# The second of two LayerNorms taken from the first one's statistics, and logits with x as the stationary side

**Profiler page.** One profiled execution on the slowest core, in us unless ns is written; L12 is line 12 of the kernel. 1 busy time (PEld: TensorE's weight loads), 2 busy tenths in 40 slices (PEclk: granted clock), 3 DMA queues, 4 the chain that ended last, 5 costly groups with the idle time before them and its releaser, 6 DMA issues.

```text
span 1064.0 us, 19780 instructions
## 1 busy us (share of the span) xinstructions
PE 954.3 (90%) x6654; PEld 776.2 (73%) x6655; DVE 636.3 (60%) x1444; ACT 318.8 (30%) x634; POOL 361.9 (34%) x481
## 2 busy tenths in 40 slices
PE   2789998999999999999999976997999999999996
PEld 2578777778777877877787765997997655555553
DVE  5567776776767777676767644633442545544554
ACT  2234134134233413323342333433442111111110
POOL 4031331331233133133313230561002555665553
PEclk9899999999999999999999988998999999999999
DMA  5121231131221213122121204799212222222221
GB/s 159 31 41 31 81 71 31 41 71 30 53 55 34 65 39 69 30 50 58 30 60 40 61 19 125 189 162 255 74 49 80 78 90 79 84 83 90 79 84 36
DMA packets 67709, 76.72 MB, mean 72 GB/s; under 512 B 9873, under 2 KB 53586, under 8 KB 67666
## 3 DMA queue, kind: packets, MB, share of 16 engines
q1 hardware_dynamic: 59682, 55.64, 21.9%
q0 software_dynamic: 7984, 20.53, 6.7%
HBM read 45.79 MB, written 21.96 MB: 64 GB/s over the span
## 4 chain that ended last, share of the span: by engine, by line
PE 52%; DVE 15%; issue 14%; POOL 11%; ACT 3%; DMA 3%; SPq 1%; DVEq 0%; POOLq 0%; ACTq 0%
PE bank L1178 13%; PE bank L1179 11%; PE bank L1180 11%; PE bank L1223 4%; PE bank L1241 3%; DVE xm L717 3%; PE bank L1464 3%; POOL x2b L484 3%; PE bank L1220 2%; DMA x3t<-scratch_xt 2%; PE bank L1481 1%; DVE z L717 1%; POOL sx L489 1%; POOL hh L489 1%; ACT y2t_x L573 1%
## 5 line engine op out<-in xcount | busy, mean ns | idle before, releaser
L1464 PE MATMUL bank<-ew,qt 128*128 x312 | 140.5, 593 | 0.8 <-ACT qt L672 0.6
L812 DVE TENSOR_TENSOR st<-bank,cs 128x512 f32<-128x512 f32 x128 | 88.2, 690 | 70.7 <-PE bank L1180 69.9
L1464 PEld LDWEIGHTS bank<-ew,qt 128*128 128x128 f32 x312 | 56.2, 190 | 57.3 <-issue 57.3
L1178 PE MATMUL bank<-sx_hi,sgu_hi 128*128 128x256 f32 x256 | 75.7, 296 | 13.3 <-DVE act_x L985 8.4
L440 POOL TENSOR_TENSOR ht_lo<-ht_x,ht_hi 128x512 fp32r<-128x512 f32 x64 | 81.4, 1305 | 0.0
L1178 PE MATMUL bank<-y2t_hi,w_hi 128*128 128x256 f32 x256 | 75.6, 295 | 3.5 <-DVE y2t_lo L853 3.3
L1178 PE MATMUL bank<-w_hi,ht_hi 128*128 128x256 f32 x256 | 78.3, 306 | 0.0
L1481 PEld LDWEIGHTS bank<-ew,st 128*128 128x128 f32 x312 | 59.2, 190 | 25.9 <-issue 19.9
L1481 PE MATMUL bank<-ew,st 128*128 x312 | 73.8, 379 | 1.5 <-DVE st L1111 1.5
L1179 PE MATMUL bank<-sx_hi,sgu_lo 128*128 128x256 f32 x256 | 74.9, 293 | 0.0
L1180 PE MATMUL bank<-sx_lo,sgu_hi 128*128 128x256 f32 x256 | 74.8, 292 | 0.0
(11 more groups left out here) (212 smaller groups left out, 2544.9 us busy)
## 6 DMA issues: line engine op xcount, KB each, us to landing
qx<-q_hl SPq DMA_DIRECT2D x128, 64.0 KB, 2.4
xin<-in_L_attn_inputs SPq DMA_DIRECT2D x16, 256.0 KB, 2.7
xr<-in_L_attn_inputs SPq DMA_DIRECT2D x16, 256.0 KB, 3.3
scratch_hy<-hh SPq DMA_DIRECT2D x16, 256.0 KB, 2.2
scratch_xn<-xm SPq DMA_DIRECT2D x16, 256.0 KB, 2.6
scratch_xt<-x3t SPq DMA_DIRECT2D x16, 256.0 KB, 3.4
x3t<-scratch_xt SPq DMA_DIRECT2D x16, 256.0 KB, 4.9
ew<-in_L_ffn_rt_gate SPq DMA_DIRECT2D x8, 512.0 KB
```

The costliest lines, as they stand in the source:

```text
L812: nc.vector.tensor_tensor(st[j % 4][:, :, :], (S0, S1)[j % 2][:, :].rearrange("p (h n) -> p h n", h=G), causal.rearrange("p (a n) -> p a n ...
L1178: mm(dst, a[0], b[0], start=start, stop=False)
L1464: ins = mm(bank[2 * par + a][:, :], xst[par][:, c, :], w[:, c, :], start=(c == 0), stop=(c == KC - 1))
```

**Old kernel.**

| what | value |
|---|---|
| median of three runs | 1059.0 us |
| the profiled execution: its time, its span | 1065.84 us, 1064.0 us |
| mean granted TensorE clock | 0.978 of full speed |
| PE (matmul) busy | 954.3 us, 90% of the span |
| PEld (weight load) busy | 776.2 us, 73% |
| DVE (VectorE) busy | 636.3 us, 60% |
| POOL (GpSimd) busy | 361.9 us, 34% |
| ACT (ScalarE) busy | 318.8 us, 30% |
| chain that ended last, by engine | PE 52%, DVE 15%, issue 14%, POOL 11% |

**Reference program.**

```python
def _layernorm(x, axis=-1, eps=1e-05):
    m = jnp.mean(x, axis=axis, keepdims=True)
    v = jnp.var(x, axis=axis, keepdims=True)
    return (x - m) / jnp.sqrt(v + eps)

def _L0_attn_ref(inputs, ...):                   # inputs: 4 x 1024 tokens of 256
    x = layer_norm(inputs, ln1_scale, ln1_bias)  # the same with eps 1e-06, then scale and bias
    q, k, v = (jnp.einsum('bsd,dhm->bshm', x, w) for w in (wq, wk, wv))
    attn = performer_causal_attention(q, k, v)   # linear attention, 16 heads of 16
    x = jnp.einsum('bshm,hmd->bsd', attn, wo) + inputs
    y = layer_norm(x, ln2_scale, ln2_bias)
    return x + jax.nn.gelu(y @ w1 + b1) @ w2 + b2

def _L0_ffn_ref(hidden_states, ...):             # 8 experts, one per token, and a shared one
    x = hidden_states.reshape(-1, h)
    logits = x @ gate_w                          # 256 x 8
    ...

x = L0_attn_inputs
x = x + _layernorm(_L0_attn_ref(_layernorm(x), ...))
x = x + _layernorm(_L0_ffn_ref(_layernorm(x), ...))
```

**Change tried.** The variance of an already normalised row follows from the row's own variance v: it is v / (v + 1e-5). So both factors, 1/sqrt(v + eps) for xn and the one for z straight from the input, are taken in one pair of GpSimd operations on 2x2 values per partition instead of 2; a constant (1 + 1e-6)^-0.5 goes into ln1's scale, once. z is computed from the input ahead of xn, and the second statistics are gone. The logits take x3t as the stationary side and the gate's weights (8 columns) as the moving side, come out with tokens on the partitions, and stand where the transpositions stood, behind the first half of w2.

```diff
+EPS_Z = EPS_OUTER * EPS_INNER / (1 + EPS_INNER)
...
-            pool.wait_ge(s_["small_c"], 3)
+            pool.wait_ge(s_["small_c"], 5)
...
+            def rsqrt_x(k):
+
+                var = lns["x"][1][:, :, 1].rearrange("p (a u) -> p a u", a=1).to_broadcast([P, 2, 2])
+                pool.wait_ge(s_["lnx"], 8 * k + 4)
+                nc.gpsimd.tensor_tensor(ve_xz[:, :, :], var, eps_x[:, :, :], ALU.add).then_inc(s_["rs_x"], 1)
+                pool.wait_ge(s_["rs_x"], 2 * k + 1)
+                nc.gpsimd.tensor_tensor(rs_xz[:, :, :], ve_xz[:, :, :], half_x[:, :, :], ALU.pow).then_inc(s_["rs_x"], 1)
...
-                if ahead:
-                    rsqrt("n", eps_i, s_["lnn"], 6 * (k + 1) + 4, s_["rs_n"], k + 1)
...
-            rsqrt("x", eps_o, s_["lnx"], 4, s_["rs_x"], 0)
-            rsqrt("n", eps_i, s_["lnn"], 4, s_["rs_n"], 0)
+            rsqrt_x(0)
             nc.gpsimd.memset(qx[:, :, :, :, :, :].bitcast(F32), 0.0).then_inc(s_["pool_c"], 1)
...
                 normalise(c, "x", xn[par], xin[par])
-                c.settle()
-                c = Chain(dve, s_["lnn"], 6, k)
-                if late(k, 1):
-                    dve.wait_ge(s_["rs_n"], 2 * k)
-                stats(c, "n", xn[par])
-                return c
 
             def in_z(c, k, par):
-                dve.wait_ge(s_["rs_n"], 2 * k + 2)
+
+                dve.wait_ge(s_["rs_x"], 2 * k + 2)
                 if late(k, 1):
                     dve.wait_ge(s_["pe_zt"], k)
-                normalise(c, "n", z, xn[par])
+                _, mv, _, _ = lns["x"]
+                for u in range(2):
+                    c.did(nc.vector.tensor_scalar(z[:, u, :], xin[par][:, u, :], mv[:, u, 0:1], rz[:, u:u + 1],
+                                                  ALU.subtract, ALU.mult))
...
-                def turn_logits():
+                def keep_logits():
                     dve.wait_ge(s_["pe_log"], k - 1)
-                    if late(k, 3):
-                        dve.wait_ge(s_["pe_lt"], k - 2)
-                    dve.wait_ge(s_["pe_wo"], k if f else NS)
-                    nc.vector.tensor_copy(lt, (R1 if m else Y)[0:E, 0:STEP]).then_inc(s_["lt_done"], 1)
...
-                    if b:
-                        turn_logits()
                     if ahead and late(k, 1):
-                        ca = in_norm(ca, k + 1, 1 - par)
+                        in_z(ca, k + 1, 1 - par)
                     norm(k, 0)
                     if ahead and late(k, 1):
-                        in_z(ca, k + 1, 1 - par)
+                        in_norm(ca, k + 1, 1 - par)
...
+            nc.vector.tensor_scalar(ln1s_c, ln1s_c, (1 + EPS_INNER) ** -0.5, None, ALU.mult).then_inc(s_["ln1s"], 1)
             split_lo(wqkv, wqkv_raw, 1)
...
                 def logits():
                     pe.wait_ge(s_["x3t_done"], k - 1)
-                    for c in range(KC):
-                        ins = mm((R1 if m else Y)[0:E, 0:STEP], gw_s[:, c, :], x3t[par][:, c, :], start=(c == 0), stop=(c == KC - 1))
+                    for u in range(2):
+                        for c in range(KC):
+                            ins = mm(U[:, LG + u * E:LG + (u + 1) * E], x3t[par][:, c, tok(u)], gw_s[:, c, :],
+                                     start=(c == 0), stop=(c == KC - 1), skip_group_check=True)
                     ins.then_inc(s_["pe_log"], 1)
...
-                        if j == 7 and b:
-                            logits()
                     otr(k, 0, m)
...
                     w2_part(0, range(8))
                 if f and b:
                     pe.wait_ge(s_["state"], 4 * k + 3)
-                    logits_turn(k)
+                    logits()
                 if f:
                     otr(k, 1, m)
```

More of the change, by code:

```diff
@@ L148, in build @@
         erev = cs[:, C_EREV:C_EREV + E]
-        half = sb("half", [P, 2])
+        half_x = sb("half", [P, 2, 2])
+        half = half_x[:, 0, :]
+        eps_x = sb("eps_x", [P, 2, 2])
         eps_o = sb("eps_o", [P, 2])
@@ L178, in build @@
                for n in ("x", "n", "a", "y", "h")}
+        ve_xz, rs_xz = sb("ve_xz", [P, 2, 2]), sb("rs_xz", [P, 2, 2])
+        rz = rs_xz[:, 1, :]
+        lns["x"] = (lns["x"][0], lns["x"][1], lns["x"][2], rs_xz[:, 0, :])
         logit = sb("logit", [P, NT, E])
-        lt = at("lt", [P, STEP], 128 * KB)[0:E, :]
         top = xr[:, 1, 0:NT]
@@ L213, in build @@
             "c_load w_load xr_ld expanded zeroed sh_w ex_w tnum_ld "
-            "small_c pool_c x2b_done htl_done rs_x rs_n rs_a rs_y rs_h "
+            "small_c pool_c x2b_done htl_done rs_x rs_a rs_y rs_h "
             "w_hi x1x_done x1t_done qh_done y2x_done y2t_done kt_done gelu hth_done x3t_done o_done att_done "
-            "w_lo x1l_done y2l_done kl_done al_done ql_done qt_done kk_done vx_done masks state norm lnx lnn "
-            "lna lny lt_done logit_done "
-            "pe_zt pe_q pe_k pe_v pe_y2t pe_kt pe_w1 pe_x3t pe_log pe_lt pe_u pe_sc pe_av pe_otr pe_att "
+            "w_lo x1l_done y2l_done kl_done al_done ql_done qt_done kk_done vx_done masks state norm lnx ln1s "
+            "lna lny logit_done "
+            "pe_zt pe_q pe_k pe_v pe_y2t pe_kt pe_w1 pe_x3t pe_log pe_u pe_sc pe_av pe_otr pe_att "
             "pe_wo pe_w2 "
@@ L320, in step @@
                 if ahead:
-                    hold(sp, s_["lnx"], 6 * (k + 1))
+                    hold(sp, s_["lnx"], 8 * (k + 1))
                     sp.dma_start(xin[par][:, :, :], pick(xv, k + 2)).then_inc(p_["xin_ld"][par], 16)
@@ L410, in _ @@
             nc.gpsimd.memset(zrow, 0.0).then_inc(s_["zeroed"], 1)
-            nc.gpsimd.memset(half[:, :], -0.5).then_inc(s_["small_c"], 1)
+            nc.gpsimd.memset(half_x[:, :, :], -0.5).then_inc(s_["small_c"], 1)
             nc.gpsimd.memset(eps_o[:, :], EPS_OUTER).then_inc(s_["small_c"], 1)
             nc.gpsimd.memset(eps_i[:, :], EPS_INNER).then_inc(s_["small_c"], 1)
+            nc.gpsimd.memset(eps_x[:, 0, :], EPS_OUTER).then_inc(s_["small_c"], 1)
+            nc.gpsimd.memset(eps_x[:, 1, :], EPS_Z).then_inc(s_["small_c"], 1)
             nc.gpsimd.memset(vx[:, :, :, :], 0.0).then_inc(s_["pool_c"], 1)
@@ L427, in rsqrt @@
                 nc.gpsimd.tensor_tensor(r[:, :], ve[:, :], half[:, :], ALU.pow).then_inc(rs, 1)
+            def rsqrt_x(k):
[4 more added lines that the diff above has]
+                nc.gpsimd.tensor_tensor(rs_xz[:, :, :], ve_xz[:, :, :], half_x[:, :, :], ALU.pow).then_inc(s_["rs_x"], 1)
             def step(k, par, f, m, b, ahead):
                 if ahead:
-                    rsqrt("x", eps_o, s_["lnx"], 6 * (k + 1) + 4, s_["rs_x"], k + 1)
+                    rsqrt_x(k + 1)
                 if b:
@@ L552, in step @@
                         act.wait_ge(s_["pe_v"], k)
+                    else:
+                        act.wait_ge(s_["ln1s"], 1)
                     for c in range(KC):
@@ L720, in in_stats @@
             def in_stats(k, i, par):
-                c = Chain(dve, s_["lnx"], 6, k)
+                c = Chain(dve, s_["lnx"], 8, k)
                 dve.wait_ge(p_["xin_ld"][par], 16 * (i + 1))
@@ L916, in step @@
                     mask(k, 1)
-                def turn_logits():
+                def keep_logits():
                     dve.wait_ge(s_["pe_log"], k - 1)
-                    if late(k, 3):
-                        dve.wait_ge(s_["pe_lt"], k - 2)
-                    dve.wait_ge(s_["pe_wo"], k if f else NS)
-                    nc.vector.tensor_copy(lt, (R1 if m else Y)[0:E, 0:STEP]).then_inc(s_["lt_done"], 1)
-                def keep_logits():
-                    dve.wait_ge(s_["pe_lt"], k - 1)
                     nc.vector.tensor_copy(logit[:, bass.ds(2 * (k - 2), 2), :],
@@ L966, in _ @@
             dve.wait_ge(s_["pool_c"], 4)
-            ca = in_norm(in_stats(0, 0, 0), 0, 0)
+            ca = in_stats(0, 0, 0)
             in_z(ca, 0, 0)
+            in_norm(ca, 0, 0)
             def x3_lo(s, par):
@@ L1250, in otr @@
                 ins.then_inc(s_["pe_otr"], 1)
[L1252 to L1256, removed]
             TAIL = 6
@@ L1265, in z_turn @@
             def z_turn(k):
-                pe.wait_ge(s_["lnn"], 6 * (k + 1))
+                pe.wait_ge(s_["lnx"], 8 * k + 6)
                 if late(k, 1):
```

**Effect.** Faster: a run takes 0.62% less time than it did.

The changed kernel took 1052.46 us (median of 11 runs, 1048.65 to 1056.37) against 1059.0 us before: a ratio of 0.9938, 95% interval 0.9914 to 0.9961. That is 6.5 us faster. The profiled execution has a span of 1048.4 us; single executions of either kernel spread over 8 to 10 us, so the two spans are not compared, only the stretches in them that repeat.

What follows compares the result with a forecast made beforehand. TensorE was taken to bound the attention loop. Gains of 5 us there, 2.9 at the start and 1.5 in the first step, less something for waits elsewhere, made about 8 us: 1051 us, between 1045 and 1058.

Steps and rivals of the forecast that it cites:

- the three terms that were forecast: Gains of about 5 us over 14 attention loop steps, 2.9 us at the start, perhaps 1.5 us in the first step.
- what waits elsewhere: An unplaced deduction from 5 + 2.9 + 1.5, leaving about 8 us; no size of its own was given.
- The loop: Attention loop, TensorE: 0.96 and 0.22 us go, eight 0.1 us passes come; about 0.4 us a step, 5 us in all.
- The rival: Attention loop: eight passes each show their 188 ns load, 1.5 against 1.18 us; 1064 us; no chance of its own given.
- VectorE's work off the path: Attention loop: only TensorE's time counts; the second LayerNorm's removed statistics, aggregation and reciprocal root lie off the path.
- The start: Kernel start: memset of qx and z both start about 2.9 us sooner, still collide, and TensorE follows.
- the wider GpSimd operation: GpSimd's wider operations were to cost a few tenths of a us, absorbed by slack.
- The first step: First attention loop step: masks queue behind the same LayerNorm round on VectorE; perhaps 1.5 us gained.

**Why the prediction was right, and where it was off.**

**The time.** Forecast was 1051 us, 8 us less than before; measured were 1052.46 us against 1059.0, 6.5 us less. The direction, the places and most sizes were right. The main cause of the gain is TensorE's own time in the logits of the attention loop: with the logits half of the change alone a step took 36.96 us, as in the full change (36.97), against 37.39 before, and the kernel 1054.22 us; with the LayerNorm half alone the step stayed at 37.35 and the kernel took 1054.94 us. The second cause is the start, some 2.4 us, which the LayerNorm half gives alone. Luck helped the total: the three terms that were forecast, 5 us in the loop, 2.9 at the start and 1.5 in the first step, make 9.4; the trace is 7.64 us ahead at the loop's end, and 1.6 us are lost right behind it. The forecast took off 1.4 us for "what waits elsewhere" without naming a place, and the loss that made up for it went with a low clock.

**The loop, right.** The forecast put 0.4 us a step on TensorE: four passes of 256 columns (0.96 us) and two small turns (0.22 us) go, eight passes of eight columns come, at an estimated 0.1 us each. They took 0.80 us together, from 419.94 to the next instruction at 420.74: net 0.38 us, and 0.42 us per step by the loop's period. From the loop's first addition to its last the traces gain 5.2 us, where 5 were forecast. TensorE's busy time over four steps fell by as much, 0.37 us a step (139.74 to 138.27 us), and its idle time did not grow. The step that carried it was to price a narrow pass by its weight load, not by its columns, and to take only part of the load's 190 ns as exposed. The Trainium skill, "TensorE: Matmul & The Clock Gate", section "LDWEIGHTS (loading the stationary operand)", gives a load the number of columns divided by 1.2 in nanoseconds, an estimate of 107 ns for 128. The trace comes near it with a load every 100 ns, though the record of each lasts 192 ns.

**The rival, wrong.** The way to a slower kernel was that each narrow pass shows its whole load, 1.5 us a step. It didn't: the records of the loads last 192 ns, but they start every 100 ns.

**VectorE's work off the path, right.** VectorE lost 22.5 us of busy time. With all of the LayerNorm saving, some 1.1 us of VectorE's time a step, and none of the logits' the loop's period moved by 0.04 us.

**The start, right in kind, 0.4 us too large.** The forecast was that z and GpSimd's 6.9 us memset move 2.9 us ahead together and still collide. They moved 2.5 us (z from 8.61 to 6.10 us) and z still took 7.31 us. The forecast let slack absorb the wider GpSimd operation; at the start there is no slack, and its 1.05 us in place of 0.73 is on the path. That is 0.3 of the 0.4 us; the rest is the first input, which landed 0.14 us later in this trace. The collision itself was shown by holding the memset until z was done: z then took 0.73 us, and the next instruction of its kind, xn, took 7.41. The Trainium skill, "SBUF — State Buffer", section "Who interferes with whom", says that VectorE's tensor_scalar can need the ports it shares with GpSimd, and that the later one then waits for the whole instruction of the other; the two traces agree, with 0.73 us ahead of the memset and 7.3 to 7.4 us beside it.

**The first step, right and then lost.** Masks were forecast to come 1.5 us sooner on top, because they queue behind the same LayerNorm round on VectorE. They do, from the first mask (st) on. The first and the last mask of the step, before and then after:

```profile
34.96 1.28 DVE L812 TENSOR_TENSOR st<-bank,cs 128x512 f32<-128x512 f32 x2
...
45.73 0.69 DVE L812 TENSOR_TENSOR st<-bank,cs 128x512 f32<-128x512 f32 x1 [0.78 <-PE bank L1180]
```

```profile
31.18 0.69 DVE L825 TENSOR_TENSOR st<-bank,cs 128x512 f32<-128x512 f32 x1 [0.33 <-PE bank L1185]
...
41.85 0.69 DVE L825 TENSOR_TENSOR st<-bank,cs 128x512 f32<-128x512 f32 x1 [0.78 <-PE bank L1185]
```

The last mask starts 3.88 us sooner, of which the start gives 2.5. But the step's end is only 2.47 us ahead. From 46 to 52.9 us the granted clock is 0.50 to 0.52, the lower level of 1.2 GHz, where before it was 1.00; matmuls of 256 columns follow each other every 0.21 us instead of 0.12. TensorE had waited 3.97 us for the qx transfer, worked from 29.5 us on, at 0.50 until 32.5 us and then at full clock, and waited again between 42 and 46 us. With 28 matmuls of no use put into the first wait, the clock stayed full through the whole step, the step ended 2.7 us sooner, and the kernel took 1047.63 us. So the missing step of the forecast is the clock. The kernel before pays it too: its granted clock is 0.50 from 31.0 to 37.6 us, at the end of a wait of 4.27 us for the same transfer. In the changed kernel the low stretches of this step lie elsewhere and are longer, some 10 us in all; why they fall where they do is open.

**Given back behind the loop.** At the loop's end the traces show 7.64 us, and from there to the router's first matmul 44.5 us instead of 42.9: 1.6 us go back. In this stretch the clock is low once more than before: both kernels have low stretches from 2 or 3 us to about 12 us behind the loop's last addition, and again from some 30 us, and the changed kernel has one between, from 19 to 25 us. Windows from 16 to 27 us behind the loop's last addition (busy us and count of PE, PEld, DVE, ACT and POOL, granted clock, DMA share, GB/s), first of the kernel before, then of the kernel after:

```profile
634.54:640.54 6.00, 3.73 (x26) 2.54 (x25) 1.94 (x4) 2.52 (x5) 3.70 (x3) 1.00 0.58 174
640.54:645.54 5.00, 4.58 (x39) 4.37 (x37) 0.38 (x1) 1.86 (x2) 0.00 (x0) 1.00 0.20 53
```

```profile
626.90:632.90 6.00, 3.56 (x17) 3.33 (x18) 1.87 (x3) 2.07 (x5) 4.04 (x4) 0.75 0.54 169
632.90:637.90 5.00, 5.00 (x30) 5.00 (x29) 0.00 (x0) 1.47 (x2) 0.00 (x0) 0.62 0.15 59
```

All four kernels run with the new logits take 44.0 to 44.5 us here, with this low stretch, and the two with the old ones 42.9, without it. So it goes with the new logits, as far as one trace of each shows; TensorE waits 1.79 us for VectorE just ahead of it instead of 0.99 before, but whether that, the narrow passes or their other place in time let the clock fall was not tried. 7.64 less 1.6 is 6.0 us, near the measured 6.5. The rest of the kernel is not in this account: from the router's first matmul to the end the trace of before takes 402.6 us and the other five 392 to 393, but that execution of before, with 1065.84 us, lay 6.8 us above its median.

**What to carry to other kernels.**

To turn a product around so that the small operand moves saves little on the passes themselves if the big operand then has to be loaded in 128-column pieces: here 0.80 us against 0.96. More of the gain, 0.22 of 0.38 us a step, came from the two turns on TensorE that the new layout makes needless; the copy that went with them was VectorE's, and nothing shows that it counted. When a change moves TensorE's waits, look at the granted clock of the stretches behind them, in both kernels, before the saving is counted: here 1.4 us of the first step and 1.6 us behind the loop were lost where a low stretch had moved or come new. For the first step a run that kept the clock up got the time back; behind the loop none was made. A collision between VectorE and a long GpSimd instruction is not removed by moving one victim out of its way; the next instruction of the same kind took its place and its 7.4 us.

**What the runs showed of the hardware that was not expected.**

A 3.6 us burst of 28 useless matmuls in a wait at 24 us left the granted clock at 1.00 through the whole first step, which ended 2.7 us sooner; each of the other five kernels has a stretch of 3 to 8 us at about 0.5 in that step, in all of them about the end of that wait, in two also at 46 to 53 us. The same kind of loss sits in the fifth step, where 40.46 us (before) and 38.75 us (new logits alone) differ by a low-clock stretch that one has and the other has not (0.63 against 1.00 over 4 us), though TensorE's wait just ahead of it was the same in both (2.03 and 2.04 us). And the reciprocal root on GpSimd grew from 0.73 to 1.05 us when its row went from two values to four, while the addition ahead of it took 0.20 us with either.
